# Second convolution copied out by ScalarE and added to the residual by accumulating transfers

**Profiler page.** The page is one execution under the profiler, slowest core; times in us unless marked ns, Lnnn a source line. Parts: engine busy times, 40 slices in busy tenths (PEclk is TensorE's granted clock), DMA queues, the critical chain, the costliest instruction groups (busy, mean ns, idle before and its releaser), DMA issues.

```text
span 1475.3 us, 20701 instructions; the slowest of 8 cores (1464.7 to 1475.3 us)
## 1 busy us (share of the span) xinstructions
PE 1342.7 (91%) x6496; PEld 611.6 (41%) x6496; DVE 1054.7 (71%) x1256; ACT 689.0 (47%) x1017; POOL 543.6 (37%) x474
## 2 busy tenths in 40 slices
PE   2799999888899999888778879999999999999998
PEld 1344444433444444333233334444444456444443
DVE  3588888788999993798469999899798966111111
ACT  4477768555688867666272433235324522300000
POOL 3324343555433341467626563444343332100000
PEclk9999999999999999999989989999999999999999
DMA  9698889878654339589982635534434169895981
GB/s 280 202 241 216 253 241 189 235 205 205 194 140 132 85 97 250 132 211 236 237 274 90 155 107 135 153 93 108 108 115 121 51 118 190 175 190 138 185 176 72
DMA packets 273867, 248.39 MB, mean 168 GB/s; under 512 B 224848, under 2 KB 224864, under 8 KB 273760
## 3 DMA queue, kind: packets, MB, share of 16 engines
q1 hardware_dynamic: 234768, 113.85, 37.5%
q0 software_dynamic: 30928, 108.05, 23.0%
q10 hardware_dynamic: 8064, 25.17, 5.9%
HBM read 129.56 MB, written 64.49 MB: 132 GB/s over the span
## 4 chain that ended last, share of the span: by engine, by line
PE 44%; DVE 18%; DMA 15%; issue 12%; ACT 4%; POOL 3%; SPq 2%; DVEq 0%; ACTq 0%; POOLq 0%
PE ps L1470 15%; PE ps L1517 8%; PE ps L1499 8%; PE ps L1488 5%; DVE val L1034 5%; DMA val<-w_gate 4%; DVE scl L1019 4%; DMA xn2d<-xn 3%; PE ps L1317 3%; DMA val<-w_up 3%; PE ps L1350 2%; DVE scl L1022 2%; SPq L607 2%; DVE bnb L985 2%; POOL out L1186 2%
## 5 line engine op out<-in xcount | busy, mean ns | idle before, releaser
L1317 PE MATMUL ps<-w,xT 128*128 128x512 bf16 x2048 | 468.1, 386 | 42.6 <-ACT vext L790 21.9
L1186 POOL TENSOR_TENSOR out<-val,scl 128x1024 bf16<-128x1024 f32 x126 | 246.0, 1952 | 520.5 <-DVE val L1037 520.3
L1470 PE MATMUL ps<-rg,xqT 128*128 128x512 bf16 (+1 forms) x1536 | 316.4, 366 | 31.3 <-DVE val L1130 29.6
L1317 PEld LDWEIGHTS ps<-w,xT 128*128 128x128 bf16 x2048 | 199.3, 99 | 283.7 <-issue 69.1
L1470 PEld LDWEIGHTS ps<-rg,xqT 128*128 128x128 bf16 x1536 | 150.1, 99 | 193.2 <-issue 47.7
L1027 DVE TENSOR_TENSOR val<-val,inv 128x1024 f32<-128x1024 f32 x126 | 186.4, 1480 | 13.9 <-DVE inv L1025 0.9
L814 ACT ACTIVATE mag<-val 128x1024 f32<-128x1024 f32 x126 | 132.5, 1052 | 107.5 <-DVE val L1027 104.7
L1037 DVE SCALAR_TENSOR_TENSOR val<-mag,val 128x1024 f32<-128x1024 f32 x126 | 167.9, 1332 | 13.8 <-DVE val L1034 0.9
L1034 DVE SCALAR_TENSOR_TENSOR val<-mag,val 128x1024 f32<-128x1024 f32 x126 | 167.3, 1328 | 12.3 <-ACT mag L814 12.3
L1019 DVE TENSOR_REDUCE scl<-val 128x64 f32<-128x1024 f32 x126 | 152.0, 1206 | 29.0 <-DMA val<-w_gate 15.3
L1517 PE MATMUL ps<-wd,hqT 128*128 128x512 bf16 x704 | 154.0, 382 | 2.1 <-DMA hqT<-hqd 2.1
(11 more groups left out here) (91 smaller groups left out, 1227.2 us busy)
## 6 DMA issues: line engine op xcount, KB each, us to landing
xb<-x_all SPq DMA_DIRECT2D x64, 512.0 KB, 5.6
cst<-conv_wT SPq DMA_DIRECT2D x32, 512.0 KB, 7.0
val<-w_gate POOLq DMA_DIRECT2D x22, 512.0 KB, 6.0
val<-w_up POOLq DMA_DIRECT2D x22, 512.0 KB, 6.1
val<-w_down POOLq DMA_DIRECT2D x22, 512.0 KB, 5.1
hqd<-out POOLq DMA_DIRECT2D x44, 256.0 KB, 2.9
xo<-x_all SPq DMA_DIRECT2D x16, 512.0 KB, 6.3
oad<-xo POOLq DMA_DIRECT2D x16, 512.0 KB, 5.8
```

The costliest lines, as they stand in the source:

```text
L1186: engine.tensor_tensor(blk(out[sl][:]), blk(val[sl][:]), scl[sl][:].unsqueeze(2).broadcast_to([128, 64, QB]), ALU.mult).then_inc(G_out, 1)
L1317: mm = engine.matmul(bank[:], xt[:, kc, i * 128:(i + 1) * 128], wq_[part, kc][:, hh * 512:(hh + 1) * 512], start=kc == 0, stop=kc == 7)
L1470: mm = engine.matmul(bank[:, 0:w], xqT[kc][:, t * 128:(t + 1) * 128], ring[occ % 2][m][kc][:, 0:w], start=kc == 0, stop=kc == 7)
```

**Old kernel.**

| | before |
|---|---|
| median of 3 runs, us | 1564.83 |
| lowest and highest run, us | 1484.96, 1570.17 |
| the profiled execution's own time, us | 1477.23 |
| its span (slowest core), us | 1475.3 |
| TensorE busy, share of the span | 91% |
| VectorE busy | 71% |
| ScalarE busy | 47% |
| GpSimd busy | 37% |

**Reference program.**

```python
def attn(x):                                  # x is the layer-normed input
    xn = rmsnorm(x, scale1)
    q, k, v = heads(xn @ qkv_w.T)             # 16 heads of 64
    q, k = exp(-0.5 * q * q), exp(-0.5 * k * k)
    kv = einsum('bhnd,bhne->bhde', k, v)      # over all 8192 rows of a batch
    z = 1 / (einsum('bhnd,bhd->bhn', q, k.sum(2)) + 1e-6)
    out = einsum('bhnd,bhde,bhn->bhne', q, kv, z)
    x = x + gamma * (out @ proj_w.T + proj_b)
    xn2 = rmsnorm(x, scale2)
    hdd = gelu(xn2 @ conv1_w.T + conv1_b)     # 1024 -> 2048
    return x + gamma * (hdd @ conv2_w.T + conv2_b)

def ffn(x):                                   # fq: blocks of 16 rounded to an FP4 grid
    h = silu(fq(x) @ fq(w_gate).T) * (fq(x) @ fq(w_up).T)     # 1024 -> 2816
    return fq(h) @ fq(w_down).T

xl = layernorm(x)                             # x: (2, 8192, 1024)
y = x + attn(xl) + ffn(xl)
```

**Modification.** ScalarE copies the halves of `conv2` from PSUM to `oat`; the matmul of the bias row goes, and so do the load of the residual and VectorE's add. GpSimd adds the copied tile to `oad` by an accumulating transfer. The bias row, times gamma, goes to memory at the start, and 16 accumulating transfers add it to all rows of `oad`, two in each of 8 beats that begin 8 beats after the first `unit`. The two bias rows get a buffer each, elsewhere, so that the loads of `xT` no longer wait for their products. The budgets of `make_plan` change: less VectorE time in the first half of `proj`, more in `conv2`.

```diff
         elif kind == 'proj':
-            cd += 4.2 if a < T_own // 2 else 0.8
+            cd += 2.8 if a < T_own // 2 else 0.8
...
         elif kind == 'conv2':
-            cd += 5.6
-            cp += 5.0
+            cd += 6.9
+            cp += 5.6
...
-    rowt = at('rowt', [1, C], F32, A0 + 40 * KB)
+    rowt = [at(f'rowt{i}', [1, C], F32, A0 + (24 + 4 * i) * KB) for i in range(2)]
...
             else:                                        # xT_load, on SP
-                sp.wait_ge(G_row, 2)
                 sp.wait_ge(P_tr, 4)
...
+        def conv2_out(t):                                # ScalarE
+            if t >= 2:
+                ac.wait_ge(L_ob[t % 2], 16 * (t // 2))
...
+            for hh in range(2):
+                ac.wait_ge(P_c2, 2 * t + hh + 1)
+                engine.copy(oat[t % 2][:, hh * 512:(hh + 1) * 512], B[6 + hh][:]
+                            ).then_inc(A_oa, 1)
...
-            elif kind == 'conv2':                        # VectorE
-                for hh in range(2):
-                    cs = slice(hh * 512, (hh + 1) * 512)
-                    ve.wait_ge(P_c2, 2 * a + hh + 1)
-                    ve.wait_ge(L_oat[a % 2], 16 * (a // 2 + 1))
-                    engine.tensor_tensor(oat[a % 2][:, cs], B[6 + hh][:], oat[a % 2][:, cs],
-                                         ALU.add).then_inc(V_oa, 1)
...
-        def oat_load(t):                                 # GpSimd
...
-            engine.dma_start(oat[t % 2][:], d_oa[t * 128:(t + 1) * 128, :]
-                             ).then_inc(L_oat[t % 2], 16)
-
-        def oat_store(t):
-            gp.wait_ge(V_oa, 2 * t + 2)
-            engine.dma_start(d_oa[t * 128:(t + 1) * 128, :], oat[t % 2][:]
-                             ).then_inc(L_ob[t % 2], 16)
+        def bias_add(t):
+            for k in range(6):
+                gp.wait_ge(L_oa[k], xo_all[k])
+            gp.wait_ge(L_c2r, 16)
+            engine.dma_start(d_oa[t * 128:(t + 1) * 128, :], d_c2r.partition_broadcast(128),
+                             accum_op=ALU.add).then_inc(L_oc, 16)
+
+        def conv2_add(t):
+            gp.wait_ge(A_oa, 2 * t + 2)
+            gp.wait_ge(L_oc, 16 * T_own)
+            engine.dma_start(d_oa[t * 128:(t + 1) * 128, :], oat[t % 2][:],
+                             accum_op=ALU.add).then_inc(L_ob[t % 2], 16)
...
-        for n, (d_b, dst) in enumerate(((d_pb, gpb), (d_c2b, gc2b))):
-            if n:
-                gp.wait_ge(G_row, n)
-            engine.dma_start(rowt[:], d_b[:]).then_inc(L_row, 16)
-            gp.wait_ge(L_row, 16 * (n + 1))
-            gp.wait_ge(L_const[4], 16)
-            engine.tensor_tensor(dst[:], rowt[:], gam[0:1, :], ALU.mult).then_inc(G_row, 1)
+        for row, d_b in zip(rowt, (d_pb, d_c2b)):
+            engine.dma_start(row[:], d_b[:]).then_inc(L_row, 16)
+        gp.wait_ge(L_row, 32)
+        gp.wait_ge(L_const[4], 16)
+        for row, dst in zip(rowt, (gpb, rowt[1])):
+            engine.tensor_tensor(dst[:], row[:], gam[0:1, :], ALU.mult).then_inc(G_row, 1)
+        gp.wait_ge(G_row, 2)
+        engine.dma_start(d_c2r[:], rowt[1][:]).then_inc(L_c2r, 16)
...
-            elif kind == 'conv1' and a == (0, 3):
-                oat_load(0)
-                oat_load(1)
             elif kind == 'conv2' and a >= 1:
-                oat_store(a - 1)
-                if a + 1 < T_own:
-                    oat_load(a + 1)
+                conv2_add(a - 1)
...
+            late = b - first_beat['unit'] - 8
+            if 0 <= late < T_own // 2:
+                bias_add(2 * late)
+                bias_add(2 * late + 1)
...
                     for m in range(16):                  # TensorE
-                        engine.matmul(B[6 + hh][:], hdT[m][:, i * 128:(i + 1) * 128],
-                                      c2[m][:, hh * 512:(hh + 1) * 512], start=m == 0,
-                                      stop=False)
-                    engine.matmul(B[6 + hh][:], ones1[:], gc2b[:, hh * 512:(hh + 1) * 512],
-                                  start=False, stop=True).then_inc(P_c2, 1)
+                        mm = engine.matmul(B[6 + hh][:], hdT[m][:, i * 128:(i + 1) * 128],
+                                           c2[m][:, hh * 512:(hh + 1) * 512], start=m == 0,
+                                           stop=m == 15)
+                    mm.then_inc(P_c2, 1)
```

More of the change, by code:

```diff
@@ L183, in build_nc @@
     d_y = nc.dram_tensor('y', [S_core, C], F32, kind='ExternalOutput').ap()
+    d_c2r = dtmp('c2r', [1, C], F32)
     d_xq = dtmp('xqd', [S_core, C], BF16)
@@ L300, in build_nc @@
     L_x2T = sem('l_x2T')
-    L_oat = sems('l_oat', 2)
+    L_c2r = sem('l_c2r')
+    L_oc = sem('l_oc')
     L_ob = sems('l_ob', 2)
@@ L328, in build_nc @@
     A_gelu = sem('a_gelu')
+    A_oa = sem('a_oa')
     V_bn = sem('v_bn')
@@ L347, in build_nc @@
     V_h = sem('v_h')
-    V_oa = sem('v_oa')
     V_y = sem('v_y')
@@ L396, in build_nc @@
     gpb = lin('gpb', [1, C], BF16)
-    gc2b = lin('gc2b', [1, C], BF16)
     eps6 = lin('eps6', [128, 1], F32)
@@ L853, in xn2_store @@
                              ).then_inc(L_xn2[t % 2], 16)
+        def conv2_out(t):
+            if t >= 2:
+                ac.wait_ge(L_ob[t % 2], 16 * (t // 2))
+            else:
+                ac.wait_ge(G_xo, T_own)
+                ac.wait_ge(V_xn2, T_own)
+                ac.wait_ge(A_c1, 16)
+                ac.wait_ge(G_c2, 16)
+            for hh in range(2):
+                ac.wait_ge(P_c2, 2 * t + hh + 1)
+                engine.copy(oat[t % 2][:, hh * 512:(hh + 1) * 512], B[6 + hh][:]
+                            ).then_inc(A_oa, 1)
         def y_load(t):
@@ L972, in scalar_program @@
                     item_g(it)
+            if kind == 'conv2':
+                conv2_out(a)
     def vector_program(engine):
@@ L1237, in c2_fold @@
                                  ).then_inc(G_c2, 1)
-        def oat_load(t):
[L1240 to L1247, removed]
-            engine.dma_start(oat[t % 2][:], d_oa[t * 128:(t + 1) * 128, :]
-                             ).then_inc(L_oat[t % 2], 16)
-        def oat_store(t):
-            gp.wait_ge(V_oa, 2 * t + 2)
-            engine.dma_start(d_oa[t * 128:(t + 1) * 128, :], oat[t % 2][:]
-                             ).then_inc(L_ob[t % 2], 16)
+        def bias_add(t):
[9 more added lines that the diff above has]
+                             accum_op=ALU.add).then_inc(L_ob[t % 2], 16)
         engine.dma_start(s1c[:], d_s1c[:]).then_inc(L_const[0], 16)
@@ L1293, in gpsimd_program @@
                 x_sum(T_own - 1)
-            elif kind == 'conv1' and a == (0, 3):
-                oat_load(0)
-                oat_load(1)
             elif kind == 'conv2' and a >= 1:
-                oat_store(a - 1)
-                if a + 1 < T_own:
-                    oat_load(a + 1)
+                conv2_add(a - 1)
             elif kind == 'drain' and a == 0:
-                oat_store(T_own - 1)
+                conv2_add(T_own - 1)
+            late = b - first_beat['unit'] - 8
+            if 0 <= late < T_own // 2:
+                bias_add(2 * late)
+                bias_add(2 * late + 1)
             for f in fold_ops.get(b, []):
@@ L1483, in tensor_program @@
                     elif g:
-                        pe.wait_ge(V_oa, 2 * (4 * g - 1) + m + 1)
+                        pe.wait_ge(A_oa, 2 * (4 * g - 1) + m + 1)
                     else:
@@ L1495, in tensor_program @@
                     if i:
-                        pe.wait_ge(V_oa, 2 * (t - 1) + hh + 1)
+                        pe.wait_ge(A_oa, 2 * (t - 1) + hh + 1)
                     pe.wait_ge(A_gelu, 16 * (g + 1))
                     for m in range(16):
-                        engine.matmul(B[6 + hh][:], hdT[m][:, i * 128:(i + 1) * 128],
-                                      c2[m][:, hh * 512:(hh + 1) * 512], start=m == 0,
-                                      stop=False)
-                    engine.matmul(B[6 + hh][:], ones1[:], gc2b[:, hh * 512:(hh + 1) * 512],
-                                  start=False, stop=True).then_inc(P_c2, 1)
+                        mm = engine.matmul(B[6 + hh][:], hdT[m][:, i * 128:(i + 1) * 128],
+                                           c2[m][:, hh * 512:(hh + 1) * 512], start=m == 0,
+                                           stop=m == 15)
+                    mm.then_inc(P_c2, 1)
             elif kind == 'down':
@@ L1511, in tensor_program @@
                     elif t == 3:
-                        pe.wait_ge(V_oa, 2 * T_own)
+                        pe.wait_ge(A_oa, 2 * T_own)
                     else:
```

**Predicted.** Bounds: VectorE's block items at the first units, xn2's store in the projection's second half, nearly all TensorE from about 885 us. 9 + 5 + 3 - 2 = 15 us off 1477 gives 1462 us, range 1445 to 1482.

**Outcome.** The edit cost 2.9% of the run time.

The changed kernel took 1515.89 to 1525.57 us, with a median of 1520.17 us, and its ratio to the kernel before is 1.0286 (95% interval 1.0186 to 1.0386): it is slower by 2.9%; the interval leaves open whether by more than 2%.

A forecast was written before the change was run, and what follows sets the result against it.

The forecast's parts named there:

- the term of 2 us for 16 more transfers of 512 KB: Against the gains: 16 more transfers that read and write memory, and a busier DMA tail, would cost 2 us.
- The rival named in the prediction: Before the first conv2 addition: slow accumulating transfers hold GpSimd, 80 us, some 1545 us; slower by over 2%: chance 0.07.
- The start: First transposing load no longer waits for both bias rows; 5 of the 6.0 us TensorE idles behind it go.
- The bias matmuls: In conv2 on TensorE: about 0.3 us goes 32 times, 8 to 10 us, counted as 9 us.
- Fewer items in the projection: Some two block items leave the projection's first half, its second half staying bound by transfers; 3 us gained.
- Nothing for VectorE's adds and for GpSimd's waits: VectorE's 32 adds and GpSimd's 67.3 us of waiting for stores go, mostly off the path; no gain counted.

**Why the prediction was wrong.**

It forecast 1462 us: 17 us gained by three terms, less 2 us for the new transfers. The measured ratio to the kernel before is 1.0286, slower.

**The step that failed: the term of 2 us for 16 more transfers of 512 KB.** They cost 69 us. Without the 16 transfers that add the bias row, and all else as changed, the kernel is faster than before by 2.5% (ratio 0.9749, 0.9663 to 0.9835). With them, the stretch from the first Silu of the units to the first conv2 tile out of PSUM takes 231.3 us instead of 161.9 (166.7 before), and the median span over the cores is 64 us longer (1503.8 against 1439.9). Added to the kernel before, they lengthen the same stretch by 73 us, some 10 of which VectorE stood for a residual load that this edit had put off. The bias transfers are the main cause of the measured outcome.

The prediction gave no row of the trace for the 2 us. Its count was off as well: 16 loads of the residual go, so by the profile GpSimd's queue moves 108.05 MB before and after. What is new is the kind of transfer and its place: on the slowest core the same bytes took 27.6% of the engines' span instead of 23.0%.

**How the time is lost.** No engine is listed as waiting for one of the 16 transfers: what waits is the work that shares the DMA engines with them. In the changed kernel they are issued from 799.6 to 902.0 us, when SP loads weights for GpSimd's fold and transposed gate and up weights, and GpSimd loads the next weight items. SP's transposes take up to 6.37 us to issue where the quick ones beside them take 1.26 (before, 2.06 at most in that stretch); a load of conv weights takes 26.02 us; and the load of a weight item, issued on GpSimd's own queue behind several bias transfers, lands after 41.98 us. The four bias transfers issued just ahead of it, within 1.7 us, landed one after the other, 15.8, 24.4, 32.9 and 40.9 us after their issue. With their source in on-chip memory the same four landed after 6.8, 9.3, 12.5 and 15.8 us, and the item's load after 12.96. VectorE stands for that item, 50.2 us in two waits, and since items and the units' own values pass through VectorE in order, TensorE stands 67.9 us behind it. Between 820 and 960 us TensorE is busy for 68.58 us, against 128.87 before.

The Trainium skill's page "DMA: Bandwidth & Descriptors" has under "Two DMAs through the same engine are not ordered" that descriptors within one queue of one DMA engine start in order, and under "Queues, rings and completion order" that each engine goes round, a packet at a time, between the queues it has work for. The trace agrees with the first in the order of these landings on GpSimd's queue; 26.02 us for the weights on SP's queue fits the second, but no run here tells a turn between queues from the memory behind them.

**Why those transfers and not others.** The one price at hand was that of a plain transfer between on-chip memory and memory, 5.2 us to land; the bias transfers landed after 21.5 us. With a tile of on-chip memory as their source, same bytes and same addition, they landed after 10.7 us, and the kernel took 1457.33 us. With 128 different rows in memory as source they landed after 18.6 us (1489.17 us); with the one row, but copied to a scratch tensor without addition, after 15.2 us (1484.51 us). Over the variant without transfers the stretch grew by 20, 39 and 37 us, and by 69 us with the row and the addition together. So 8 MB in that place, added from on-chip memory, explain 20 of the 69 us; a source in memory, the repeated row and the addition each make it dearer, and none alone gives the loss. What a plain copy of different rows from memory to memory costs was not measured, nor what happens inside the DMA engine or the memory, nor another place in the program for the transfers.

**The rival named in the prediction had the right transfers and the wrong wait.** It said that accumulating transfers might take several times a plain one and hold GpSimd up, at some 1545 us; any time slower by over 2% had a chance of 0.07. They did take four times as long to land (21.5 against 5.2 us). But the wait it named, GpSimd standing before the first conv2 addition until all bias transfers are through, does not show: nothing is listed as waiting for them, and ScalarE's copies waited only 0.5 us for a buffer. The hold came earlier, through loads. That its 1545 us lie nearer to the measured time than the forecast is therefore in part luck.

**Terms that had the right sign, and their sizes.**
- The start, counted at 5 us: 10 us by the medians (first matmul of the projection at 586.1 instead of 596.1 us). The first transposing load goes out at 51.5 instead of 69.8 us. The 6.0 us that TensorE idled right behind that load were not all that hung on it: SP issues the loads of the input in the same order, so by the code these came late as well. VectorE's wait for them fell from 35.5 to 20.7 us in all. No run isolates this.
- The bias matmuls, 9 us: the conv2 stage is 12.4 us shorter (406.8 to 394.4). Two halves go through TensorE in 6.91 us instead of 3.77 + 3.88, and 16 times 0.74 us is 11.8.
- Fewer items in the projection, 3 us: the projection itself is 1.5 us shorter, as its second half is still bound by the stores of xn2; the units begin 8.5 us sooner behind it. With the old budgets put back, both times without the bias transfers, the ratio to the kernel before is 0.9786 instead of 0.9749, which the intervals don't tell apart.
- Nothing for VectorE's adds and for GpSimd's waits: no stage contradicts it, and no run isolates it.

Without the failed step the sum was too small rather than too large: with the bias transfers left out, the remaining parts gain some 28 us in the median span over the cores (1467.8 to 1439.9), not 17.

**What to carry to other kernels.**

Price a new transfer by the way it goes: a transfer of the same bytes from memory to memory is not the one between memory and on-chip memory that the profile shows, and reading one row many times or adding at the destination makes it dearer still. A transfer that nobody waits for is not free; look at which loads share its queue and its stretch, and which engine stands behind them. A value that can be added while the tile is still on chip, as here the bias row, would need no transfer of its own; no run here tried one.

**What the runs showed of the hardware that was not expected.**

- The DMA engines can be busier and move less, by the profile's count of bytes: 0.77 of their time at 126 GB/s with the bias transfers, 0.52 at 135 GB/s before, in the same stretch.
- An estimate from the share that GpSimd's queue has of the engines' span (medians over the cores, beside the variant without the transfers): one bias transfer takes (0.2895 x 1503.8 - 0.2375 x 1439.9) / 16 = 5.8 us of all 16 engines; fed from on-chip memory, (0.27 x 1448.8 - 0.2375 x 1439.9) / 16 = 3.1 us. In the same way it is 3.9 us for the one row copied without addition and 4.3 us for 128 different rows. The loss goes in that order: 16 transfers take some 49, 62, 68 and 93 us of the engines, and the stretch grew by 20, 37, 39 and 69 us. Whether the time of their packets also holds waiting for other traffic is not shown.
- GpSimd takes longer to issue an accumulating transfer, 0.93 us in the median for the copied conv2 tiles and 1.17 us for the bias adds, which come two in a row, against 0.53 us for the row copied without addition, two in a row as well.
